# Values' products moved from GpSimd to ScalarE, and leaving sums added four tiles at a time, in a four-layer graph network

**Trace summary.** How to read it: one execution, slowest core, us unless ns; L and a number is a source line. 1 busy time by engine, 2 the same in 40 slices (tenths; PEclk the granted TensorE clock), 3 DMA queues, 4 the chain that set the end, 5 groups by cost and what they waited for, 6 DMA issues and landing times. The chain is left out here.

```text
span 2278.7 us, 45279 instructions
## 1 busy us (share of the span) xinstructions
PE 2182.1 (96%) x17873; PEld 1442.3 (63%) x17873; DVE 1793.9 (79%) x3755; ACT 968.4 (42%) x1074; POOL 355.9 (16%) x116
## 2 busy tenths in 40 slices
PE   8999999999999999999999999798987999999997
PEld 3544456444444444444666666687876999999996
DVE  8888884666666666667676666688887999999998
ACT  5443444000000000003565655112143999999995
POOL 0000000000000000000010100001010577556563
PEclk9999999999999999999999999899998999999999
DMA  9878882000000001002766666222251021220311
GB/s 338 271 235 279 258 266 81 27 10 11 18 10 19 10 9 56 1 0 65 218 208 209 209 208 187 77 85 84 84 176 60 11 86 47 64 88 27 97 39 38
DMA packets 206716, 243.17 MB, mean 107 GB/s; under 512 B 10602, under 2 KB 171692, under 8 KB 206508
## 3 DMA queue, kind: packets, MB, share of 16 engines
q1 hardware_dynamic: 206508, 240.46, 33.9%
HBM read 206.80 MB, written 33.62 MB: 106 GB/s over the span
## 5 line engine op out<-in xcount | busy, mean ns | idle before, releaser
L1111 DVE SCALAR_TENSOR_TENSOR acc<-ps,NN,acc 128x256 f32<-128x256 f32 x992 | 426.5, 479 | 194.2 <-PE ps L1145 166.9
L1976 PE MATMUL ps<-V,m_pos 128*128 128x130 f16 x4096 | 479.0, 218 | 22.6 <-DVE m_neg L1808 22.6
L1231 ACT ACTIVATE step<-s_bc,s_less 128x1024 int8<-128x1024 f32 x452 | 475.6, 1135 | 21.6 <-DVE m_neg L1808 16.4
L1978 PE MATMUL ps<-V,m_neg 128*128 128x130 f16 x4096 | 478.5, 221 | 0.0
L1976 PEld LDWEIGHTS ps<-V,m_pos 128*128 128x128 fp8e5 x4096 | 400.7, 98 | 31.2 <-DVE m_neg L1808 31.1
L1978 PEld LDWEIGHTS ps<-V,m_neg 128*128 128x128 fp8e5 x4096 | 391.3, 96 | 0.0
L1145 PE MATMUL ps<-w2hi,HT_hi 128*128 128x512 f16 x1024 | 388.1, 379 | 0.8 <-PEq L273 0.8
L1145 PE MATMUL ps<-w2lo,HT_hi 128*128 128x512 f16 x1024 | 388.1, 379 | 0.0
L1145 PE MATMUL ps<-w2hi,HT_lo 128*128 128x512 f16 x1024 | 388.1, 379 | 0.0
L1004 PE MATMUL ps<-S,hi 128*128 128x512 f16 x992 | 327.5, 381 | 5.2 <-DVE lo L830 5.2
L1722 POOL TENSOR_SCALAR step<-s_bc,s_less 128x1024 int8<-128x1024 f32 x60 | 295.9, 4932 | 176.5 <-DVE m_neg L1808 176.5
(11 more groups left out here) (223 smaller groups left out, 2502.4 us busy)
## 6 DMA issues: line engine op xcount, KB each, us to landing
raw<-in_adj_t SPq DMA_DIRECT2D x256, 512.0 KB, 4.8
mask<-m SPq DMA_DIRECT2D x64, 256.0 KB, 5.5
raw<-mask SPq DMA_DIRECT2D x128, 128.0 KB, 2.1
M<-mask SPq DMA_DIRECT2D x32, 512.0 KB, 5.0
w2raw<-in_w SPq DMA_DIRECT2D x32, 256.0 KB, 3.0
xr<-x SPq DMA_DIRECT2D x32, 256.0 KB, 5.2
x<-xn SPq DMA_DIRECT2D x32, 256.0 KB, 4.5
s_bc<-s_rows SPq DMA_DIRECT2D x16, 512.0 KB, 4.4
```

The lines of the kernel that those rows point to most:

```text
L1111: dve.scalar_tensor_tensor(acc[:, n], ps[:, n % 8, k * D:(k + 1) * D], weight, acc[:, n], ALU.mult, ALU.add).then_inc(chain, 1)
L1231: return act.activation(net.step[:, g % AHEAD, :, j], net.s_bc[:, h % 2].rearrange("p (r i) -> p r i", i=RB), ACT.Sign, bias=net.s_less[:, ...
L1976: pe.matmul(ps[:, t, 0:W2], m_pos[:, slot, t // 2, j, part].bitcast(F8), V[:, jt, h, 0].rearrange("p q f -> p (q f)"), start=go, stop=stop)
L1978: return pe.matmul(ps[:, t, W2:2 * W2], m_neg[:, slot, t // 2, j, part].bitcast(F8), V[:, jt, h, 1].rearrange("p q f -> p (q f)"), start=F ...
```

**Old kernel.**

- time, median of 3 runs: 2280.72 us (2278.03 to 2281.81)
- span of the profiled execution: 2278.7 us
- busy: TensorE, VectorE, ScalarE, GpSimd: 2182.1, 1793.9, 968.4, 355.9 us
- the chain that ended last: VectorE 17%, TensorE 3%, ScalarE 2% of the span
- TensorE idle before the transposes of the third layer's pipeline, for xn: 26.5 us, 8 times
- TensorE idle in the fourth layer's, for m_neg: 22.6 us, 49 times
- GpSimd's pair products (L1207, 128x1040): 16 x 2022 ns
- ScalarE, mean of one: 128x1040 copy (L1218); 128x512 (L1352); 128x260 (L1746): 1080; 596; 388 ns
- ScalarE step (L1231, 128x1024, with bias): 452 x 1135 ns, 475.6 us busy
- VectorE, mean of one: 128x1040 (L1224); 128x260 (L1822, L1824): 1234; 422, 425 ns

**Task.**

```python
# each layer: x = layernorm(x + layer(x, adj));  N = 4096 rows of 256
# layer 0:  relu(adj @ (x @ W) + b)
# layer 1:  node = x @ W1;  relu(adj @ einsum(node, x @ W2[k]) + node @ b)
# layer 2:  h = x @ w;  e = f_src[:, None] + f_dst[None, :]
#           relu(softmax(where(adj > 0, e, -1e18)) @ h)
# layer 3, for each of 4 heads of 64 columns:
#           Wh = x @ W[h];  e = leaky_relu(s_i[:, None] + s_j[None, :], 0.2)
#           softmax(where(mask, e, -inf)) @ Wh
```

**Patch.** The per-row factor is applied by ScalarE's activation (`scale=` takes one number for each partition) in place of a product on GpSimd (or, at the end of a layer, on VectorE). In the second layer's stage it reads the projection from PSUM, so that the copy `h` is gone. In the third layer's stage 32 short activations for each pair of blocks are spread over two blocks. The factor 2048 between the halves of the fourth layer's values is gone (the lift is 5.0 in place of 3.0 + log 2048), so the sums of both halves are added plainly, by one reduction over four tiles (`PARTS` 2 in place of 4).

```diff
@@ stage_second
-            for b in range(nb - 2):                       # GpSimd
-                pool.wait_ge(root_ready, b + 1)
-                at_least(pool, vlo_ready, b)
-                r = rr[:].rearrange("p (t o) -> p t o", o=1)
-                pool.tensor_tensor(v32[:, :, 0:D], h[:], r.broadcast_to([P, TB, D]), ALU.mult).then_inc(v_ready, 1)
-                pool.tensor_copy(v32[:, :, D:D + 1], r).then_inc(v_ready, 1)
...
-            def projection(b):
-                act.wait_ge(projected, b + 1)
-                at_least(act, v_ready, 2 * b)
-                act.activation(h[:], ps[:, 5:5 + TB, 0:D], ACT.Copy).then_inc(resident, 1)
...
+            def values(b):
+                act.wait_ge(root_ready, b + 1)
+                at_least(act, vlo_ready, b)
+                for t in range(TB):
+                    act.activation(v32[:, t, 0:D], ps[:, 5 + t, 0:D], ACT.Copy, scale=rr[:, t:t + 1]).then_inc(v_ready, 1)
+                act.activation(v32[:, :, D:D + 1], rr[:].rearrange("p (t o) -> p t o", o=1), ACT.Copy).then_inc(v_ready, 1)
...
-                    if k == 2 and b >= 2:
-                        projection(b - 2)
...
+                    if k == 5 and b >= 2:
+                        values(b - 2)
...
@@ pair_products, pair_hi, pair_lo
-def pair_products(net, pool, q):
-    pool.wait_ge(net.exps, q + 1)
-    at_least(pool, net.low_done, 2 * q)
-    for pn in range(2):
-        pool.tensor_tensor(net.v2[:, pn], net.WhB[:].rearrange("p t h f -> p (t h) f"),
-                           net.e[:, pn].rearrange("p (n o) -> p n o", o=1).broadcast_to([P, 2 * TB * H, FH]), ALU.mult)\
-            .then_inc(net.v2_ready, 1)
+def pair_products(net, act, q, pn, part):
+
+    if part == 0:
+        act.wait_ge(net.exps, q + 1)
+        at_least(act, net.low_done, 2 * q - 1 + pn)
+    half = TB * H
+    for n in range(part * half, (part + 1) * half):
+        last = act.activation(net.v2[:, pn, n], net.WhB[:, n // H, n % H], ACT.Copy, scale=net.e[:, pn, n:n + 1])
+    if part == 1:
+        last.then_inc(net.v2_ready, 1)
...
-    act.activation(pair_values(net, q, pn, 0), net.v2[:, pn], ACT.Copy, scale=1.0 / LOW).then_inc(net.hi_done, 1)
+    act.activation(pair_values(net, q, pn, 0), net.v2[:, pn], ACT.Copy).then_inc(net.hi_done, 1)
...
-    dve.scalar_tensor_tensor(pair_values(net, q, pn, 1), pair_values(net, q, pn, 0), -LOW, net.v2[:, pn],
-                             ALU.mult, ALU.add).then_inc(net.low_done, 1)
+    dve.tensor_tensor(pair_values(net, q, pn, 1), net.v2[:, pn], pair_values(net, q, pn, 0), ALU.subtract)\
+        .then_inc(net.low_done, 1)
@@ stage_softmax
-            for q in range(nb // 2 - 1):                  # GpSimd
-                pool.wait_ge(resident, 2 * q + 2)
-                pair_products(net, pool, q)
...
-                    if b >= 4 and b % 2 == 0 and k in (1, 3):
-                        pair_hi(net, act, b // 2 - 2, k // 2)
+                    if b >= 4 and b % 2 == 0 and k in (0, 1):
+                        pair_products(net, act, b // 2 - 2, 1, k)
+                        if k == 1:
+                            pair_hi(net, act, b // 2 - 2, 1)
...
                         pair_exps(net, act, b // 2 - 1)   # k == 5, odd b >= 3
+                        act.wait_ge(resident, b - 1)
+                        pair_products(net, act, b // 2 - 1, 0, 0)
+                    if k == 6 and b >= 3 and b % 2:
+                        pair_products(net, act, b // 2 - 1, 0, 1)
+                    if k == 7 and b >= 3 and b % 2:
+                        pair_hi(net, act, b // 2 - 1, 0)
...
-                    if k in (4, 6) and b >= 4 and b % 2 == 0:
-                        pair_lo(net, dve, b // 2 - 2, k // 2 - 2)
+                    if k in (1, 4) and b >= 4 and b % 2 == 0:
+                        pair_lo(net, dve, b // 2 - 2, k // 4)
@@ stage_attend
-    PARTS = 4
+    PARTS = 2
...
-            pair_products(net, pool, QLAST)               # GpSimd
...
-                    if g == AHEAD + 2:
-                        for pn in range(2):
-                            pair_hi(net, act, QLAST, pn)
+                    if AHEAD < g <= AHEAD + 2:
+                        pn = g - AHEAD - 1
+                        for part in range(2):
+                            pair_products(net, act, QLAST, pn, part)
+                        pair_hi(net, act, QLAST, pn)
...
-                        dve.tensor_scalar(u[:, t], sums[:, :, :, 1], 1.0 / LOW, None, ALU.mult).then_inc(left, 1)
-                        dve.wait_ge(left, (n * PARTS + part) * 2 + 1)
-                    dve.tensor_tensor(u[:, t], u[:, t], sums[:, :, :, 0], ALU.add).then_inc(left, 1)
+                        dve.tensor_reduce(u[:, t], sums.rearrange("p t s q f -> p t s f q"), AX.X, ALU.add)\
+                            .then_inc(left, 1)
```

More of the change, by code:

```diff
@@ L17 @@
-import math
 from contextlib import ExitStack
@@ L54 @@
 LIFT2 = 96
-LIFT = 3.0
+LIFT = 5.0
 KLOW = -15.0
@@ L669, in stage_second @@
     xt_lo = net.take("xt_lo", [P, TB, DC, P], F32R)
-    h = net.take("h", [P, TB, D], F32)
     assert net.at <= net.arena + net.AT_RAW
@@ L698, in stage_second @@
     SC = 3
+    V_STEPS = TB + 1
     WEIGHTS = K // 2
@@ L711, in stage_second @@
         (w_in, whi_ready, wlo_ready, hi_ready, lo_ready, pe_done, evac_done, sd_ready, chain, turned, xhi_ready,
-         projected, resident, scored, root_ready, v_ready, vhi_ready, vlo_ready, s_hi, s_lo, wa_ready,
+         projected, scored, root_ready, v_ready, vhi_ready, vlo_ready, s_hi, s_lo, wa_ready,
          top_turned, top_done, powers) = sems(
-            ctx, nc, "a", "w whi wlo hi lo pe evac sd chain turned xhi projected resident scored root v vhi vlo "
+            ctx, nc, "a", "w whi wlo hi lo pe evac sd chain turned xhi projected scored root v vhi vlo "
                           "shi slo wa ttop top pow")
@@ L741, in _ @@
                 sp.wait_ge(q, 16 * (nb // 2))
-        @blk.gpsimd
-        def _(pool):
-            for b in range(nb - 2):
-                pool.wait_ge(root_ready, b + 1)
-                at_least(pool, vlo_ready, b)
-                r = rr[:].rearrange("p (t o) -> p t o", o=1)
-                pool.tensor_tensor(v32[:, :, 0:D], h[:], r.broadcast_to([P, TB, D]), ALU.mult).then_inc(v_ready, 1)
-                pool.tensor_copy(v32[:, :, D:D + 1], r).then_inc(v_ready, 1)
         @blk.scalar
@@ L773, in turned_hi @@
                 act.activation(xt_hi[:], turned_tiles, ACT.Copy).then_inc(xhi_ready, 1)
-            def projection(b):
-                act.wait_ge(projected, b + 1)
-                at_least(act, v_ready, 2 * b)
-                act.activation(h[:], ps[:, 5:5 + TB, 0:D], ACT.Copy).then_inc(resident, 1)
             def mantissa(b):
                 act.wait_ge(scored, (b + 1) * SC)
-                at_least(act, v_ready, 2 * b)
                 act.activation(rr[:], g[:], ACT.Exp).then_inc(root_ready, 1)
+            def values(b):
[4 more added lines that the diff above has]
+                act.activation(v32[:, :, D:D + 1], rr[:].rearrange("p (t o) -> p t o", o=1), ACT.Copy).then_inc(v_ready, 1)
             def values_hi(b):
-                act.wait_ge(v_ready, 2 * b + 2)
+                act.wait_ge(v_ready, V_STEPS * (b + 1))
                 act.activation(tiles(V2, b)[:, :, 0], v32[:], ACT.Copy).then_inc(vhi_ready, 1)
@@ L813, in _ @@
                         turned_hi(b - 1)
-            projection(end - 1)
             evacuate(end)
+            mantissa(end - 1)
+            values(end - 1)
             deviation(end)
-            mantissa(end - 1)
+            values_hi(end - 1)
             turned_hi(end)
-            values_hi(end - 1)
-            projection(end)
             mantissa(end)
+            values(end)
             values_hi(end)
@@ L890, in scores @@
                 k2 = tiles(net.k2, b)
-                dve.wait_ge(resident, b + 1)
+                dve.wait_ge(projected, b + 1)
                 c.step(dve.tensor_scalar(k2, score_sums, LOG2E, ROUND, ALU.mult, ALU.add))
@@ L897, in scores @@
                 c.step(dve.scalar_tensor_tensor(g[:], k2, -LN2, score_sums, ALU.mult, ALU.add))
[L899 to L905, removed]
             def values_lo(b):
                 dve.wait_ge(vhi_ready, b + 1)
-                dve.wait_ge(v_ready, 2 * b + 2)
+                dve.wait_ge(v_ready, V_STEPS * (b + 1))
                 dve.tensor_tensor(tiles(V2, b)[:, :, 1], v32[:], tiles(V2, b)[:, :, 0], ALU.subtract)\
@@ L958, in _ @@
                         values_lo(b - 2)
+            scores(end - 1)
             sums(end)
@@ L961, in _ @@
             statistics(end)
-            scores(end - 1)
             root(end)
             apply(end)
-            values(end - 1)
+            values_lo(end - 1)
             turned_lo(end)
-            values_lo(end - 1)
             scores(end)
@@ L970, in _ @@
             dve.reduce_max(k_top[:], net.k2[:], AX.X).then_inc(top_done, 1)
-            values(end)
```

(29 more changed lines are left out.)

**Outcome.** The edit saved 0.95% of the run time.

The changed kernel takes 2258.5 us (median, 2257.76 to 2259.9), the kernel before 2280.9 us: a ratio of 0.9905 (95% interval 0.9888 to 0.9922), 22.4 us less. The profiled spans are 2278.7 and 2256.0 us, 22.7 us apart.

| stretch | before, us | after, us | difference |
|---|---|---|---|
| up to the third layer's pipeline | 1447.6 | 1445.0 | -2.6 |
| third layer's pipeline | 315.7 | 290.8 | -24.9 |
| fourth layer's pipeline, to the end | 515.4 | 520.2 | +4.8 |

A forecast was written before the change was run, and what follows sets the result against it. It took TensorE to bound the second layer, GpSimd's products to delay the third, and VectorE never to rest in the fourth: 2280.7 - 1 - 27 - 4 = 2249 us, range 2237 to 2266.

The forecast's parts named there:

- the term of the fourth layer's pipeline: Fourth layer's pipeline: cheaper leaving sums save 0.9 us a head, 14 us in all, of which -4 us is left.
- Seven blocks of 4.6 us, -32 us: Third layer's pipeline: seven blocks with GpSimd's products last 21.1 us against 16.6 without; removing the 4.6 us each gives -32 us.
- ScalarE's short products at 0.25 us, hidden in all but the last two blocks: Third layer's pipeline: sixteen products, 4 us, fit on ScalarE, except in the last two such blocks, +2 us each.
- Net -27 us in the third layer's pipeline: Third layer's pipeline: -32 us from seven blocks, +2 us in each of the last two, net about -27 us.
- The second layer: -1 us in its tail: Second layer's pipeline: bound by TensorE, so moving its values' product gains only about 1 us, in the tail.
- The cap that the forecast named: Fourth layer's pipeline: ScalarE works 29.4 of 31 us and TensorE 30.0, so only -4 us of the gain is left.
- never rests: Fourth layer's pipeline: VectorE was said to have no rest, so less work in its leaving sums would save time.
- The way to the other side: Short activations cost 0.5 us, turned rows come late, the fourth layer's first head starves by 8 us: 2288 us; slower 0.05.

**Why the prediction was right or wrong.**

The prediction said 2249 us, with 2237 to 2266 us as the range; 2258.5 us was measured, a gain of 22.4 us where 32 were forecast. The direction and the main mechanism were right; the term of the fourth layer's pipeline had the wrong sign, and two smaller terms were off. That the total lies well inside the range is owed in part to the range's width: the fourth layer's term alone missed by 9 us.

**Main cause of the outcome.** The third layer's pipeline takes 290.8 us in place of 315.7. Before, GpSimd's two products of a pair (4.01 us) ran while VectorE prepared the next rows. Four mask operations (2.81 us in place of 1.14) and a short tensor_tensor ahead of the rows (1.70 in place of 0.16) stretched, TensorE waited about 3 us in each of seven blocks, and behind each of these waits its granted clock was at 1.2 GHz for 3.4 us (0.70 on average over 5.7 us). Two runs show it. With only these products moved to ScalarE the kernel took 2251.2 us against 2280.7 beside it. With the whole change in place and GpSimd multiplying the same numbers for nobody it took 2281.7 us, and this pipeline 310.4 us in place of 290.8. So 19.6 of the 24.9 us come from GpSimd's silence and not from the new order. The other 5 us no run assigns: in that run the first block's wait was 1.2 us and the second block kept its full clock, so it did not repeat the old course in every block.

**Seven blocks of 4.6 us, -32 us.** Right: after the change such a block lasts 16.3 us in place of 21.1, and TensorE does not wait in it for the next rows.

**ScalarE's short products at 0.25 us, hidden in all but the last two blocks.** Right in the price: 16 take 3.94 us, 0.246 each at their pace, and one alone 336 ns. "ScalarE: Activation LUTs" in the Trainium skill (What ACT_TABLE_LOAD costs) gives 186 ns plus 0.833 ns an element and 93 ns for each per-row operand, 333 ns for 65 elements by an estimate from that page; the trace agrees with its 336. They fit narrowly: in one of the steady blocks VectorE is done with the turned rows at 1576.30 us, and TensorE starts to load for the projection at 1576.45. In the last two such blocks ScalarE also makes steps of the fourth layer and copies the turned rows late; there TensorE's projection waits 1.6 and 1.5 us (2 each forecast). It waits 1.0 us in the first such block too, which was not forecast.

**Net -27 us in the third layer's pipeline.** Measured -24.9. The forecast's own terms, 32 less twice 2, give 28; it wrote 27. With only the products moved, and the low halves at their old places, this pipeline lost 28.7 us. What the sum left out is that the diff also moves the low half of a pair from k = 4 and 6 to k = 1 and 4. At k = 1 it stands on VectorE ahead of the block's sums, and TensorE then waits 0.6 to 1.0 us for the rows in six blocks: 3.8 us between the two kernels.

**The second layer: -1 us in its tail.** From the last transposes that stand among this layer's matmuls to the third layer's first product it is 27.0 us in place of 28.2: -1.2, as forecast to 0.2 us. The other 1.4 of the measured 2.6 us lies ahead of the tail and says nothing of the change, since profiled runs of kernels that are alike up to there differ by 2.1 us in it.

**The fourth layer: -0.9 us a head, of which -4 us in all is left.** This is the step that failed. It priced the work rightly (a reduction of 1040 elements takes 1.24 us, two of them 2.5) and was right that with the old sums VectorE sets the pace at most head ends. But it took ScalarE's and TensorE's load for what would cap the gain, and overlooked that the diff also cuts the sums coarser, from four parts to two. A part can be added only when TensorE has finished all its tiles. With two parts of four tiles VectorE waits for them at the head ends, 15.3 us in all, against 1.8 with the old sums in the same kernel; and that kernel took 2258.4 us, the time of the change. So the 0.9 us saved a head became waiting. With four reductions of 0.70 us each, 0.3 us a head more work than two, the kernel took 2251.4 us, 7.1 less, and most heads 30.4 us in place of 31.0. The cap that the forecast named is thus not what ate the gain; how near it is stays open, as TensorE works 30.0 of those 30.4 us. The forecast also read "never rests" from a head in which VectorE works 30.2 of 31.0 us. That head takes 31.0 us with every form of the sums; what sets its pace no run here shows.

ScalarE's products for the last pair, which the prediction named (8 us of ScalarE's work) but did not price by themselves, cost time in the first head alone: VectorE, in program order, waited 1.1 and 5.1 us for their high halves, TensorE then 3.8 us for masks, and it got 1.2 GHz for 3.4 us behind that. With these products back on GpSimd the kernel took 2254.2 us, 4.3 less. So the term was +4.8 us and not -4: nothing from the sums, about 4.3 us lost to the last pair, and the rest, 0.5 us, behind TensorE's last product, where the final parts are coarser too (15.9 us with two parts, 15.4 with four, in every run).

**The way to the other side** (a short activation costing 0.5 us) did not happen; 0.25 us was measured. With all terms: -2.6 - 24.9 + 4.8 = -22.7 us, the difference of the profiled spans.

**What to carry to other kernels.**

An engine off the critical path can be on it through another: look in the timeline for operations of VectorE that take many times their usual length, and see what GpSimd does at that moment; the price depends on which operations it meets, and a wait of 3 us for TensorE is mostly paid a second time in clock (behind 12 of the 13 such waits in the third layer's pipelines of the kernel before and of the changed kernel with GpSimd multiplying for nobody at the old moment). Where an engine must take over another's results at a fixed point, the size of the pieces is a cost of its own: a cheaper operation over larger pieces starts later and leaves more to do behind the last result, and can give back all that it saves. A piece of work moved along in program order, as the low half here, may cost what the main move earns; test it by itself.

**What the runs showed of the hardware.**

A tensor_tensor of GpSimd holds up certain operations of VectorE that start while it runs: one 128x2 tensor_tensor of VectorE took 1.70 us in place of 0.16, four mask operations 2.81 in place of 1.14, two tensor_scalar 2.07 in place of 0.74, 3.1 to 3.2 us lost for 4.0 to 4.5 us of GpSimd's work. The 128x2 tensor_tensor started at 1581.53 us and ended at 1583.23, where GpSimd's product ended at 1583.20; its length was 1.69 to 1.70 us in all six blocks in which it was met. A reciprocal of 128x2 elements was not held up (0.15 us, as without GpSimd). "SBUF — State Buffer" in the Trainium skill (Who interferes with whom) says that VectorE instructions with two inputs there contend with a GpSimd instruction that reads, and that one-input ones do in the two-port modes; by that rule, the traces agree for the tensor_tensor, and for the tensor_scalar they show the stretch, not the mode.

The moment counts sharply. Products that GpSimd made for nobody in the changed kernel cost the third layer's pipeline 19.6 us at the old moment and 12.1 us when they began 1.3 us later (2281.7 against 2270.7 us for the kernel), since TensorE then waited about 1.2 us and kept its full clock. And a wait of 3 us does not always cost clock: in the first of these two runs the clock stayed at 1.00 behind one wait of 2.99 us and fell behind five others as long.
